# A decoder layer's opening: one block by token halves in place of eight blocks over all tokens

**Profiler page.** How to read it: one execution, slowest core, us unless ns; L and a number is a source line. 1 busy time by engine, 2 the same in 40 slices (tenths; PEclk the granted TensorE clock), 3 DMA queues, 4 the chain that set the end, 5 groups by cost and what they waited for, 6 DMA issues and landing times. The chain is left out here.

```text
span 687.4 us, 14553 instructions
## 1 busy us (share of the span) xinstructions
PE 617.0 (90%) x5596; PEld 460.4 (67%) x5596; DVE 562.3 (82%) x1175; ACT 461.3 (67%) x758; POOL 309.9 (45%) x402
## 2 busy tenths in 40 slices
PE   4576999999999869899999899999999999899994
PEld 2375678999998754333333348788999888677773
DVE  2867599999998956989888338899999994789887
ACT  2526578888886746445666466797878887857661
POOL 1582454555466851133111127288898877001001
PEclk9879999999999999999999999999999999999998
DMA  7300000000004301100000003201110000000001
GB/s 245 104 1 0 2 1 1 2 2 2 1 2 124 123 1 32 33 1 2 0 1 1 1 1 93 62 2 33 31 32 2 1 2 2 0 2 2 1 2 31
DMA packets 11196, 16.94 MB, mean 25 GB/s; under 512 B 1516, under 2 KB 8824, under 8 KB 10872
## 3 DMA queue, kind: packets, MB, share of 16 engines
q1 hardware_dynamic: 10984, 16.02, 7.8%
q10 hardware_dynamic: 144, 0.01, 0.0%
HBM read 10.26 MB, written 0.52 MB: 16 GB/s over the span
## 5 line engine op out<-in xcount | busy, mean ns | idle before, releaser
L874 ACT ACTIVATE BIG<-BIG,PBIAS 128x512 f32<-128x512 f32 x208 | 143.4, 709 | 36.8 <-DVE BIG L953 36.1
L913 DVE TENSOR_TENSOR RM<-PS,RM 128x512 f32<-128x512 f32 x192 | 127.7, 676 | 14.6 <-ACT BIG L889 11.1
L889 ACT ACTIVATE BIG<-PS 128x512 f32<-128x512 f32 x208 | 119.9, 580 | 19.8 <-PE PS L809 14.5
L953 DVE TENSOR_TENSOR BIG<-BIG,PS 128x512 f32<-128x512 f32 x200 | 131.6, 676 | 0.0
L787 POOL TENSOR_TENSOR BIG<-BIG 128x512 f16<-128x512 f32 x96 | 111.6, 1164 | 11.1 <-ACT BIG L879 4.0
L807 PE MATMUL PS<-QH,CT 128*128 128x256 f16 (+1 forms) x408 | 112.1, 275 | 2.6 <-DVE RM L913 1.7
L808 PE MATMUL PS<-QL,CT 128*128 128x256 f16 (+1 forms) x408 | 112.0, 275 | 0.0
L809 PE MATMUL PS<-QH,CT 128*128 128x256 f16 (+1 forms) x408 | 112.0, 274 | 0.0
L837 PE MATMUL PS<-VN,BIG 128*128 128x129 f32 x832 | 111.7, 277 | 0.0
L1573 ACT ACTIVATE BIG<-PS 128x1024 f32<-128x1024 f32 (+3 forms) x96 | 73.7, 811 | 49.5 <-PE PS L1513 49.3
L837 PEld LDWEIGHTS PS<-VN,BIG 128*128 128x128 f32 x832 | 101.2, 191 | 1.0
(11 more groups left out here) (365 smaller groups left out, 1236.8 us busy)
## 6 DMA issues: line engine op xcount, KB each, us to landing
BIG<-BIG SPq DMA_DIRECT2D x2, 2048.0 KB, 8.8
VN<-in_ctx SPq DMA_DIRECT2D x1, 3200.0 KB
BIG<-in_L_ffn_W SPq DMA_DIRECT2D x6, 256.0 KB, 3.1
XN<-in_L_ffn_W SPq DMA_DIRECT2D x6, 256.0 KB, 2.9
BIG<-BIG SPq DMA_DIRECT2D x32, 32.0 KB, 1.8
XT<-in_L_ffn_W SPq DMA_DIRECT2D x4, 256.0 KB, 3.6
SQUARES<-in_squares SPq DMA_DIRECT2D x1, 960.0 KB, 5.2
ROWS_ALL<-in_rows SPq DMA_DIRECT2D x1, 576.0 KB, 6.0
```

Source lines behind the costliest of these rows:

```text
L874: act.activation(slot(b), slot(b), ACT.Exp, bias=PBIAS[0:rows_of(chunk(b)[1]), :]).then_inc(s_pr, 1)
L889: act.activation(slot(b), score_bank(b), ACT.Copy).then_inc(s_scc, 1)
L913: dve.tensor_tensor(r, score_bank(b), r, ALU.max).then_inc(s_ring, 1)
L953: dve.tensor_tensor(s2, s2, m.unsqueeze(1).broadcast_to([P, 2, QW]), ALU.subtract).then_inc(s_sub, 1)
```

**Timings so far.**

- median of 3 runs: 691.72 us (687.79 to 692.33)
- profiled execution: 689.13 us, span 687.4 us
- busy TensorE: 617.0 us (90%)
- busy VectorE: 562.3 us (82%)
- busy ScalarE: 461.3 us (67%)
- busy GpSimd: 309.9 us (45%)
- TensorE busy in 30 to 40 us, granted clock: 6.81 of 10 us, 0.55
- TensorE busy in 60 to 70 us, granted clock: 5.40 of 10 us, 1.00
- TensorE busy in 120 to 130 us, granted clock: 10.00 of 10 us, 1.00

**Task.**

```python
x = x + local_attn(layernorm(x))      # the part that is restaged
x = x + cross_attn(ctx, layernorm(x)) # its queries are part of it too
...
# local_attn(input), 16 heads of 8, windows of 3 tokens:
x = layer_norm(input, g1, b1)
q, k, v = x @ Wq + bq, x @ Wk + bk, x @ Wv + bv
out_f = attn over tokens t-2..t ;  out_r = attn over tokens t..t+2
out = concat([out_f, out_r]) @ Wfb + bfb
out = layer_norm(out + x, g2, b2)
return gelu(out @ Wo + bo)
# cross_attn(img, comb):
q = comb @ Wq + bq ; k = img @ Wk + bk ; v = img @ Wv + bv
x = softmax(q @ k.T) @ v
return layernorm(comb + x) * gamma + beta
```

**Modification.** The opening's blocks are gone; its work stands ahead of the first attention in the same block, engine by engine. After the local chunks, the two token halves (tiles 0 to 3, tiles 4 to 7) run separately: the first in the opening, the second between the first items of the score stream, at fixed items. Context lots 5 to 13 are turned and copied between items too, and a score of the first chunk waits only for its own lot. Sums of the local exponentials move from VectorE into TensorE's accumulation. The two query products become one by a matrix folded beforehand (`Wq` times `Wk` transposed), and biases go in as columns. The context is loaded before the late weights, in two parts.

```diff
+        def opening_pe(pe):
...
+            local_scores(pe, 0)
+            local_scores(pe, 1)
+            local_scores(pe, 2)
+            local_sums(pe, 0)
+            turn_lots(pe, range(0, 2))
+            local_spread(pe, 0)
+            local_sums(pe, 1)
+            local_spread(pe, 1)
+            local_sums(pe, 2)
+            join(pe, 0)
+            matrices(pe)
+            local_spread(pe, 2)
+            turn_lots(pe, range(2, 3))
+            early_turn(pe, 2, 0)
+            mixing_matrix(pe)
+            local_out(pe, 0)
+            turn_lots(pe, range(3, 4))
+            local_turn_back(pe, 0)
+            turn_lots(pe, range(4, 5))
+            early_turn(pe, 3, 0)
+            early_fold(pe, 0)
...
+        def opening_dve(dve):
...
+            local_shift(dve, 0)
+            local_shift(dve, 1)
+            local_invert(dve, 0)
+            local_shift(dve, 2)
+            local_divide(dve, 0)
+            keep_lots(dve, range(0, 2))
+            local_invert(dve, 1)
+            local_divide(dve, 1)
+            local_invert(dve, 2)
+            early_statistics(dve, 2, 0)
+            local_divide(dve, 2)
+            early_apply_dve(dve, 2, 0)
+            keep_lots(dve, range(2, 4))
+            local_add(dve, 0)
+            early_statistics(dve, 3, 0)
+            keep_lots(dve, range(4, 5))
+            early_apply_dve(dve, 3, 0)
+            early_low(dve, 0)
...
+        def local_sums(pe, c):
+
+            pe.wait_ge(s_lexp, c + 1)
+            if c == 2:
+                pe.wait_ge(s_la, 1)
+            for k in range(3):
+                for j in range(3):
+                    mm = pe.matmul(PS[0:TW, SUMS_BANK[c], k * HEADS:(k + 1) * HEADS],
+                                   PR[:, j, c * CW + k * TW:c * CW + (k + 1) * TW], ident[:, 0:P:HD], start=(j == 0),
+                                   stop=(j == 2))
+            mm.then_inc(s_lst, 1)
...
+        def early_fold(pe, g):
+            b = KEY_BIAS_BANK[g]
+            pe.wait_ge(s_gk, NORMS.index((3, g)) + 1)
...
+            pe.matmul(group_in(GROUP_BANKS[g][1], GROUP_TILES[g]), FOLD[:, 0:P], NATW[:, columns_of(GROUP_TILES[g])],
+                      start=True, stop=True).then_inc(s_qf, 1)
+            for t in GROUP_TILES[g]:
+                pe.matmul(PS[:, b, t:t + 1], NATW[:, t * P:(t + 1) * P], FOLD[:, P + 1:P + 2], start=True, stop=False)
+                mm = pe.matmul(PS[:, b, t:t + 1], ONES[:, :], BIASES[:, :], start=False, stop=True)
+            mm.then_inc(s_cb, 1)
...
+        TURN_LOT_AT = {2 * b - 8: b for b in range(5, CTX_LOTS - 1)}
+        TURN_LOT_AT[18] = CTX_LOTS - 1
+
+        def opening_queries_pe(pe, t):
+            if t == 7:
+                join(pe, 1)
+            if t in TURN_LOT_AT:
+                turn_lots(pe, [TURN_LOT_AT[t]])
+            if t == 15:
+                early_turn(pe, 2, 1)
+            if t == 18:
+                local_out(pe, 1)
+            if t == 21:
+                local_turn_back(pe, 1)
+            if t == 28:
+                early_turn(pe, 3, 1)
+            if t == 31:
+                early_fold(pe, 1)
+            if t == LAG - 1:
+                pe.wait_ge(s_cbs, EARLY_QUERIES)
+
+        def opening_queries_act(act, t):
+            if t == 13:
+                early_apply_act(act, 2, 1)
+            if t == 16:
+                early_keep(act, 2, 1)
+            if t == 19:
+                local_gelu(act, 1)
+                act.activation(EXPT[:, :], NEGHALF[:, 0:1], ACT.Exp).then_inc(s_expt, 1)
+            if t == 26:
+                early_apply_act(act, 3, 1)
+            if t == 29:
+                early_keep(act, 3, 1)
+            if t == 32:
+                early_high(act, 1)
+
+        def opening_queries_dve(dve, t):
+            if t - 1 in TURN_LOT_AT:
+                keep_lots(dve, [TURN_LOT_AT[t - 1]])
+            if t == 9:
+                early_statistics(dve, 2, 1)
+            if t == 22:
+                local_add(dve, 1)
+                early_statistics(dve, 3, 1)
+            if t == 33:
+                early_low(dve, 1)
...
+                    if n == 0 and c == 0:
+                        pe.wait_ge(s_ctx_kept, CTX_LOTS if j == BLOCKS - 1 else j // 2 + 1)
```

More of the change, by code:

```diff
@@ L126, in decoder_kernel @@
+        s_normed = sem("norm_applied_by_vector")
         s_ctx_turned, s_ctx_hi, s_ctx_lo, s_ctx_kept, s_idh = (sem(n) for n in (
             "context_turned", "context_high", "context_low", "context_kept", "fp16_identity"))
[L129 to L242, removed]
@@ L247, in decoder_kernel @@
         ctx_tail = a["ctx_1024"][0, KT * P:CTX, :]
[L249 to L265, removed]
         CN16 = BIG[:, 17700:17700 + KT * P].bitcast(F16).rearrange("p (k t d) -> p k t d", k=2, d=P)
         CTX_LOTS = (KT + 3) // 4 + 1
+        FIRST_LOTS = 6
         def lot_of(b):
@@ L307, in turn_lots, with keep_lots @@
                 mm.then_inc(s_ctx_turned, 1)
-        def keep_lots(eng, lots, on_vector=False):
+        def keep_lots(dve, lots):
             for b in lots:
                 cols = lot_of(b)[3]
-                to, turned = CT[:, :, cols], turned_bank(b)[:, :, 0:cols.stop - cols.start]
-                eng.wait_ge(s_ctx_turned, b + 1)
-                if on_vector:
-                    eng.tensor_copy(to, turned).then_inc(s_ctx_kept, 1)
-                else:
-                    eng.activation(to, turned, ACT.Copy).then_inc(s_ctx_kept, 1)
@@ L320, in early_loads, with loads @@
-        def early_loads(sp):
-            sp.dma_start(VTAIL[:, 0:P], ctx_tail).then_inc(s_ctx, 16)
+                dve.wait_ge(s_ctx_turned, b + 1)
+                dve.tensor_copy(CT[:, :, cols], turned_bank(b)[:, :, 0:cols.stop - cols.start]).then_inc(s_ctx_kept, 1)
+        def loads(sp):
+            rows = a["x"][0].rearrange("(t p) d -> p t d", p=P)
+            sp.dma_start(X[:, 0:HT, :], rows[:, 0:HT, :]).then_inc(s_x, 16)
+            sp.dma_start(SQUARES[:, 0:EARLY, :], a["squares"][:, 0:EARLY, :]).then_inc(s_sq, 16)
+            sp.dma_start(X[:, HT:, :], rows[:, HT:, :]).then_inc(s_x2, 16)
@@ new lines, in decoder_kernel, with group_tiles, tiles_slice @@
+        NATW = NAT[:, :, :].rearrange("p t d -> p (t d)")
+        GROUP_TILES = (range(0, HT), range(HT, TT))
+        GROUP_BANKS = ((0, 1), (7, 6))
+        KEY_BIAS_BANK = (2, 7)
+        NORMS = [(1, 0), (1, 1), (2, 0), (3, 0), (2, 1), (3, 1)]
+        BY_SCALAR = [(2, 1), (3, 1)]
+        BY_VECTOR = [(2, 0), (3, 0)]
+        EARLY_QUERIES = len(GROUP_TILES)
+        def group_tiles(stage, g):
+            return range(g * HT, (g + 1) * HT) if stage == 1 else GROUP_TILES[g]
+        def tiles_slice(r):
+            return slice(r.start, r.stop)
@@ new lines, in columns_of, with tile_in, group_in, early_statistics @@
+        def columns_of(r):
+            return slice(r.start * P, r.stop * P)
+        def tile_in(b, r, t):
+            return PS[:, b, (t - r.start) * P:(t - r.start + 1) * P]
+        def group_in(b, r):
+            return PS[:, b, 0:len(r) * P]
+        def early_statistics(dve, stage, g):
+            m, tiles = NORMS.index((stage, g)), group_tiles(stage, g)
+            if stage == 1:
+                dve.wait_ge((s_x, s_x2)[g], 16)
+            else:
+                dve.wait_ge(s_lz if stage == 2 else s_added, g + 1)
+            for t in tiles:
+                done = dve.bn_stats(ST[:, t, :], tile_in(GROUP_BANKS[g][0], tiles, t) if stage == 2 else X[:, t, :])
+            done.then_inc(s_gst, 1)
+            dve.wait_ge(s_gst, m + 1)
+            for t in tiles:
+                done = dve.bn_aggr(MV[:, t, :], ST[:, t, :])
+            done.then_inc(s_gag, 1)
+            dve.wait_ge(s_gag, m + 1)
+            own = tiles_slice(tiles)
+            if stage == 1:
+                dve.tensor_scalar(VE[:, own], MV[:, own, 1], 1.0 + INNER_EPS, INNER_EPS * OUTER_EPS, ALU.mult,
+                                  ALU.add).then_inc(s_gvar, 1)
+            else:
+                dve.tensor_scalar(VE[:, own], MV[:, own, 1], INNER_EPS if stage == 2 else OUTER_EPS, None,
+                                  ALU.add).then_inc(s_gvar, 1)
@@ new lines, in normed, with early_apply_dve @@
+        def normed(stage, g):
+            return (NAT if stage == 2 else XN), group_tiles(stage, g)
+        def early_apply_dve(dve, stage, g):
+            to, tiles = normed(stage, g)
+            dve.wait_ge(s_grs, NORMS.index((stage, g)) + 1)
+            for t in tiles:
+                done = dve.tensor_scalar(to[:, t, :], tile_in(GROUP_BANKS[g][0], tiles, t) if stage == 2 else X[:, t, :],
+                                         MV[:, t, 0:1], RS[:, t:t + 1], ALU.subtract, ALU.mult)
+                if stage == 1:
+                    done.then_inc(s_normed, 1)
+            if stage > 1:
+                done.then_inc(s_normed, 1)
@@ new lines, in early_apply_act, with opening_turn @@
+        def early_apply_act(act, stage, g):
+            to, tiles = normed(stage, g)
```

(260 more changed lines are left out.)

420 lines of the change are left out of this document (116 added, 304 removed).

**Estimate beforehand.** No engine bounds the first 77.7 us, a chain of round trips cut by block ends; VectorE paces the scores after. About 15 us gained, 9 to 10 given back, net 5 to 6: 685.5 us from 691.7, range 679 to 690.5.

**After the run.** The edit cost 1.4% of the run time.

The kernel became slower: 700.68 us median of 4 runs (699.65 to 703.02) against 692.03 us of the kernel before (687.79 to 692.92, with one run more than in the table ahead), a ratio put at 1.0145 with an interval of 1.0114 to 1.0175; the two medians alone give 1.0125. The profiled execution after took 703.02 us (span 700.9), that of before 689.13 us (span 687.4).

A forecast was written before the change was run, and what follows sets the result against it.

The forecast's parts named there:

- VectorE is the pacer: From the first score on, VectorE was said to pace the first 38 items, scores alone, at 0.65 us each.
- the giving back: Between the first items, the other half's work and nine lots were to return some 9 to 10 us of the gain.
- VectorE's added work (9.3 us): Between the first items: nine copies at 0.58 us, two norms' statistics at 1.4 each, the addition and the low part.
- TensorE's 12 us: Work added to TensorE between the first items: lots at 0.5 us each, join, transposes, fold; set against its idle share.
- scores 15 us earlier: In the opening, the first half running alone was to start scores about 15 us earlier than 77.7 us.
- The strongest way to the other side: In-order queues add up the moved work, 24 us against 15 gained, ending near 700 us; slower by over 1%: chance 0.06.
- two table loads: Two loads of 1.3 us each, counted in the 24 us that might add up instead of overlapping.

**Why the prediction was wrong.**

**The main cause.** Between the first score and the first shift TensorE sets the pace, and it had no room for the second token half, which the change moved there. The first score came 6.9 us earlier (70.76 us instead of 77.67), but the stretch behind it grew by 18.0 us, from 28.2 to 46.2. With the second half's work left out (its queries then being copies of the first half's) it fell to 34.1 us, by 12.1, and the kernel from 1.0145 to 0.9961 of the time before, about 12.7 us. Part of that is a collision with GpSimd, told below: with the collision removed already, leaving the second half out still took the kernel from 696.82 to 687.79 us, 9.0 us, which is more than the 6.9 us won.

TensorE's busy time accounts for the 12.1 us: it differs by 11.55 us (41.85 to 30.30). Of these, 9.1 us are the second half's join, transposes, projection and fold at the same clock (39.37 us with them in the run with VectorE's copies made twice, told next, where the granted clock was 1.00 behind the first 4 us, and 30.30 without them at 1.00 behind the first 3.5 us). The other 2.5 us come of two spells of about 3 us at a granted clock of 0.51, behind stands of 2.0 and 1.0 us in which TensorE waited for VectorE.

Two runs told the pacer apart. With TensorE's turns of nine context lots made three times, 5.4 us more of busy time, the kernel took 706.54 us, 1.0241 of the time before (1.0215 to 1.0266), 6.6 us over the change alone. With VectorE's copies of the same lots made twice, 4.5 us more of busy time, it took 701.54 us, 1.0153 (1.0128 to 1.0178), 0.6 us over it.

**The step that failed: "VectorE is the pacer."** The prediction read the run of 23 maxima in 14.9 us, 0.65 us each, as VectorE's limit. It priced the giving back by VectorE's added work (9.3 us) and set TensorE's 12 us against an idle share for which its rows, of 0 to 75 us, have no figure. In just those 14.90 us TensorE was busy for all 14.90 and VectorE for 14.80: six score matmuls starting 0.109 us apart take 0.65 us as well. Both engines were full, the larger addition counts, and in the whole stretch TensorE had 1.6 us to spare. The amounts of work were sized well. VectorE's 23.90 us grew by 10.8, of which some 3.0 are stalls, so 7.8 us of work against 9.3; TensorE's 26.58 us grew by 12.8 where the two slow spells were missing (to 39.37), against 12. What was given back came to 18.0 us instead of 9 to 10: 12.1 for the second half, and 5.9 with the lots alone.

**The step that was mis-sized: scores 15 us earlier.** They started 6.9 us earlier. The way up to the second chunk was right (divided from 38.4 us, forecast 37 to 39). Behind it the join of the first half ended at 47.0 us instead of 43. It began only at 41.5 us, behind the third chunk's sums, which stand ahead of it in TensorE's order (38.2 to 41.7 us), and it ran at a granted clock of 0.50: its four tiles took 5.5 us where the second half's four tiles in the stream took 2.8 us. The half was then 2.9 us late behind the gelu (54.9 us against 52) and 7.2 us behind the second norm (65.2 against 58), because this norm stood behind GpSimd: four scalings of 128x128 took 4.37 us while GpSimd was at its context lots (1.02 us each). Held back until the norm was through, these lots let the scalings take 1.11 us, and from the first scaling to the first score it was 8.3 us instead of 11.8. Last, the fold and its key biases took 5.3 us (65.23 to 70.5) at a granted clock of 0.50. The same work for the second half, at a granted clock of 1.00, took 2.8 us (107.97 to 110.8). TensorE had stood for 7.4 us ahead of the first half's last step, and for 4.1 us with the lots held back, where the fold's product still took its 2.08 us.

**A cause that was missing: VectorE and GpSimd exclude each other.** Two VectorE operations on 128x2 elements in the first chunk's maxima took 1.06 and 2.27 us instead of 0.16 each; each ended with one of two additions of GpSimd over all tokens. With these additions moved behind the maxima the two took 0.21 and 0.32 us, and the stand of 1.0 us and the spell of lower clock behind it were gone too. Both stalls removed together, this one and that of the four scalings, brought the kernel from 1.0145 to 1.0068 of the time before, 5.3 us: a second cause, smaller than the first, and by itself not enough to turn the outcome. It overlaps the first, as the collision of the 128x2 operations went away with the second half's work too, so the 12.7 and the 5.3 us do not add up. The Trainium skill says in SBUF — State Buffer, section SBUF: two separate sides, that VectorE and GpSimd share one pair of ports by a lock that is held for a whole instruction, and that VectorE operations in a two-port mode, or with two SBUF inputs against a GpSimd operation that reads SBUF, take part in it; the ends of these operations in the trace agree (1.06 us ending at 108.44, GpSimd's addition at 108.43).

**The strongest way to the other side hit the number by luck.** The prediction put "near 700 us" on the case that TensorE's 12 us, VectorE's 9.3 us and two table loads add up instead of overlapping, and 700.68 us was measured. But they do not all add up: VectorE's work was for the most part taken into its waits, as the run with its copies made twice shows. Both terms of that sum were off (18.0 us given back and 6.9 won, not 24 and 15) and by about the same amount, so their difference came out near the measured one. What it had right is that TensorE's added work is not hidden.

**What stays open.** In the profiled pair another 2.4 us are lost behind the first shift, where TensorE's mean granted clock is 0.98 instead of 0.99; no run shows why. Nor does one show why the clock falls within the stretch: with VectorE's copies made twice TensorE stood for 2.0 and 1.0 us at the same two places, and for 6.5 us in all against 4.3, and the granted clock stayed at 1.00. The second half put elsewhere in the stream, or back into the opening, was not tried.

**What to carry to other kernels.**

Before work is put between the steps of a stream, add up each engine's busy time in just that stretch: a run of one engine's operations without gaps names one full engine, not the only one, and here TensorE's 14.90 of 14.90 us stood beside VectorE's 14.80 in the same window of the profile. What is moved out of a serial opening into a full stream is not hidden, only moved. An opening's stands, here 7.4 us of TensorE at one place, may be a cheaper place for it; no run here tried that. When GpSimd's elementwise work is moved in time, check which VectorE operations on SBUF it will now meet on the critical path.

**What the runs showed of the hardware.**

A VectorE operation with two SBUF inputs of 128x2 elements, 0.16 us when alone, took up to 2.27 us under a GpSimd addition of 128x1024. Maxima of 128x512 reading PSUM and SBUF ran beside the same two additions (86.89 to 91.59 us in the kernel before) at their usual 0.65 us apart. A row of four scalings from SBUF to SBUF paid about the price of one GpSimd instruction each: 4.37 us for four beside subtractions of 1.02 us, 1.11 us without them. Four scalings that read PSUM took 1.36 us beside such subtractions.

TensorE's granted clock was at its lower level, 0.50, for the opening's last step behind stands of 4.1 and of 7.4 us alike; shortening the stand by 3 us won those 3 us, but not the clock. In the stream it fell to that level behind stands of 2.0 and 1.0 us and was back within 3.4 us, while in the run with VectorE's copies made twice it stayed at 1.00 behind stands of the same lengths.
